# Gathers of a sparse attention loop made two steps ahead on two engines, and two copies moved to a third

### What does this kernel compute?

```python
qkv = jnp.einsum('oc,bcl->bol', qkv_w, gn(x))         # q, k, v: 4 heads of 64, 4096 tokens
blk_scores = einsum(block means of q, block means of k)  # 64 x 64 blocks of 64 tokens
_, lut = jax.lax.top_k(blk_scores, 6)                  # six key blocks for each query block
kg, vg = take(k blocks, lut), take(v blocks, lut)      # the gather
s = jnp.einsum('bhnqd,bhnkd->bhnqk', qr, kg) * scale   # 64 queries x 384 keys
p = jax.nn.softmax(s, axis=-1)
o_s = jnp.einsum('bhnqk,bhnkd->bhnqd', p, vg)
o_l = linear attention over the blocks that were not picked, then proj_lw, proj_lb
x = x + out_w @ (o_s + o_l)
```

### Which lines change?

ScalarE and VectorE make their gathers LEAD = 2 pairs ahead instead of one. Their register loads are taken out of `gather` and stand earlier in the step: on VectorE ahead of maxima, on ScalarE between store_probs and exp. ScalarE's gather is moved from the step's start to its end, behind exp. In odd steps pick 2 of both blocks (lower partitions) is copied by ScalarE and not by GpSimd: GpSimd then loads four registers and makes four copies, ScalarE loads four and makes four. TensorE's and SyncE's programs are unchanged.

```diff
+LEAD = 2
 # GpSimd
+            pool_four = [pool_regs[j] for j in (0, 1, 3, 4)]
                             for p in range(NP):
-                                pool.load(pool_regs, pair_offsets(hl, p)[:, :, 0:3])
+                                mine = 3 - p % 2
+                                regs = pool_four if p % 2 else pool_regs
+                                pool.load(regs, pair_offsets(hl, p)[:, :, 0:mine])
                                 if p >= GD:
                                     pool.wait_ge(s_o, hd * NP + (p - GD + 1))
                                     settle(pool)
-                                for j in range(6):
-                                    off = pool.snap(pool_regs[j], min_val=0, max_val=LAST)
-                                    last = pool.tensor_copy(G[p % GD][0:D, j // 3, j % 3, :],
+                                for j in range(2 * mine):
+                                    off = pool.snap(regs[j], min_val=0, max_val=LAST)
+                                    last = pool.tensor_copy(G[p % GD][0:D, j // mine, j % mine, :],
                                                             KVB[0:D, bass.ds(off, KVW)])
 # ScalarE
-            act_regs = [act.alloc_register(f"offset{k}") for k in range(2)]
+            act_regs = [act.alloc_register(f"offset{k}") for k in range(4)]
+            act_two = [act_regs[k] for k in (1, 3)]
+                            def load_offsets(p):
+                                act.load(act_regs if p % 2 else act_two, pair_offsets(hl, p)[:, :, 3 - p % 2:4])
                             def gather(p):
-                                act.load(act_regs, pair_offsets(hl, p)[:, :, 3:4])
                                 if p >= GD:
                                     act.wait_ge(s_o, hd * NP + (p - GD + 1))
                                 for blk in range(2):
-                                    off = act.snap(act_regs[blk], min_val=0, max_val=LAST)
+                                    if p % 2:
+                                        off = act.snap(act_regs[2 * blk], min_val=0, max_val=LAST)
+                                        copy(G[p % GD][0:D, blk, 2, :], KVB[0:D, bass.ds(off, KVW)])
+                                    off = act.snap(act_regs[2 * blk + 1], min_val=0, max_val=LAST)
                                     last = copy(G[p % GD][D:P, blk, 0, :], KVB[D:P, bass.ds(off, KVW)])
                                 last.then_inc(s_ga, 1)
-                            gather(0)
+                            for p in range(LEAD):
+                                load_offsets(p)
+                                gather(p)
                             for p in range(NP + 1):
-                                if p + 1 < NP:
-                                    gather(p + 1)
                                 if p >= 1:
                                     store_probs(p - 1)
+                                if p + LEAD < NP:
+                                    load_offsets(p + LEAD)
                                 if p < NP:
                                     exp(p)
+                                if p + LEAD < NP:
+                                    gather(p + LEAD)
 # VectorE
+                            def load_offsets(p):
+                                dve.load(dve_regs, pair_offsets(hl, p)[:, :, 4:6])
                             def gather(p):
-                                dve.load(dve_regs, pair_offsets(hl, p)[:, :, 4:6])
...
-                            gather(0)
+                            for p in range(LEAD):
+                                load_offsets(p)
+                                gather(p)
                             for p in range(NP):
+                                if p + LEAD < NP:
+                                    load_offsets(p + LEAD)
                                 maxima(p)
-                                if p + 1 < NP:
-                                    gather(p + 1)
+                                if p + LEAD < NP:
+                                    gather(p + LEAD)
                                 if p >= 6 and p % 4 == 2:
                                     normalise((p - 6) // 4)
```

### Where does the old version spend its time?

The page is one execution under the profiler, slowest core; times in us unless marked ns, Lnnn a source line. Parts: engine busy times, 40 slices in busy tenths (PEclk is TensorE's granted clock), DMA queues, the critical chain, the costliest instruction groups (busy, mean ns, idle before and its releaser), DMA issues.

```text
span 10206.2 us, 191259 instructions
## 1 busy us (share of the span) xinstructions
PE 8750.6 (86%) x58476; PEld 5955.0 (58%) x58476; DVE 4846.5 (47%) x11779; ACT 3512.1 (34%) x8599; POOL 3205.7 (31%) x8100
## 2 busy tenths in 40 slices
PE   8978898788987889888898888988889888898888
PEld 5555565555655556555565555656556555565555
DVE  4454444544445444554445544455444554445544
ACT  1144421444214442144421444214442144421444
POOL 2323333233332333223232233323323233232332
PEclk9966699666996669966699666996669966699666
DMA  2111121111211112121121211212112121121211
GB/s 89 58 35 28 40 79 58 36 27 42 77 58 36 27 42 76 58 37 27 45 73 58 37 27 47 71 58 38 27 49 69 58 38 27 51 67 58 40 25 55
DMA packets 828759, 497.65 MB, mean 49 GB/s; under 512 B 591312, under 2 KB 788112, under 8 KB 825424
## 3 DMA queue, kind: packets, MB, share of 16 engines
q1 hardware_dynamic: 827728, 485.16, 18.3%
HBM read 68.68 MB, written 33.55 MB: 10 GB/s over the span
## 4 chain that ended last, share of the span: by engine, by line
PE 59%; issue 21%; DVE 8%; DMA 3%; POOL 3%; ACT 2%; SPq 1%; POOLq 1%; ACTq 1%; DVEq 0%
PE PS L607 11%; PE PS L792 9%; PE PS L803 8%; PE PS L814 7%; PE PS L667 7%; DVE arena L1187 4%; DMA arena<-arena 3%; PE PS L624 3%; PE PS L756 3%; PE PS L647 3%; PE PS L881 2%; DVE arena L1100 1%; PE PS L690 1%; ACT arena L950 1%; PE PS L692 1%
## 5 line engine op out<-in xcount | busy, mean ns | idle before, releaser
L950 ACT ACTIVATE arena<-PS 128x384 f32<-128x384 f32 (+5 forms) x3552 | 1459.5, 439 | 3612.4 <-PE PS L803 1470.0
L545 POOL COPY arena<-arena 64x129 f32 x6144 | 1510.6, 288 | 1743.4 <-PE PS L814 1480.5
L792 PE MATMUL PS<-arena 64*64 64x192 f32 x8192 | 940.0, 547 | 762.9 <-issue 319.5
L607 PE MATMUL PS<-arena 128*128 128x256 f32 x6144 | 1362.0, 380 | 44.2 <-DMA arena<-arena 41.6
L607 PEld LDWEIGHTS PS<-arena 128*128 128x128 f32 x6144 | 1157.3, 189 | 270.3 <-issue 91.3
L485 POOL TENSOR_TENSOR arena<-arena 128x512 f32<-128x512 f32 x768 | 804.4, 1069 | 1491.7 <-PE PS L607 1477.2
L1100 DVE COPY arena<-PS 64x260 f32<-64x260 f32 (+2 forms) x1272 | 633.9, 514 | 1291.5 <-PE PS L607 526.7
L1308 DVE TENSOR_REDUCE SM<-PS 128x1 f32<-128x384 f32 x1024 | 570.5, 557 | 1080.4 <-PE PS L792 1080.4
L1100 DVE COPY arena<-arena 64x129 f32 x4096 | 680.2, 229 | 799.7 <-issue 799.6
L814 PEld LDWEIGHTS PS<-arena 128*64 128x64 f32 x12288 | 740.7, 220 | 328.6 <-issue 328.6
L814 PE MATMUL PS<-arena 128*64 128x65 f32 x12288 | 929.5, 323 | 0.0
(11 more groups left out here) (102 smaller groups left out, 9932.5 us busy)
## 6 DMA issues: line engine op xcount, KB each, us to landing
arena<-arena SPq DMA_DIRECT2D x1792, 128.0 KB, 3.2
arena<-arena SPq DMA_DIRECT2D x768, 144.5 KB
BUF<-in_x SPq DMA_DIRECT2D x18, 2048.0 KB, 11.4
arena<-arena SPq DMA_DIRECT2D x2048, 16.2 KB, 3.3
out<-BUF SPq DMA_DIRECT2D x64, 512.0 KB, 2.6
arena<-in_taps SPq DMA_DIRECT2D x96, 288.0 KB, 3.6
W<-in_w SPq DMA_DIRECT2D x2, 768.0 KB, 5.7
WP<-in_wp SPq DMA_DIRECT2D x1, 512.0 KB, 5.1
```

The source lines that it names most:

```text
L545: last = pool.tensor_copy(G[p % GD][0:D, j // 3, j % 3, :], KVB[0:D, bass.ds(off, KVW)])
L607: last = nc.tensor.matmul(bank(i)[:, a * 256:(a + 1) * 256], lhsT=TW[n % 2][:, a * CH + k * P:a * CH + (k + 1) * P], rhs=src[:, k // 2:k / ...
L792: last = nc.tensor.matmul(PS[D * blk:D * (blk + 1), 2 * (p % 2) + side, 0:3 * D], lhsT=(lower, upper)[side][:, cols], rhs=G[p % GD][rows, ...
L950: return nc.scalar.activation(o, i, ACT.Copy)
```

### How fast was the old version?

| | |
|---|---|
| median of 3 runs | 10221.4 us (10219.0 to 10221.4) |
| profiled execution | 10208.1 us, of it span 10206.2 |
| TensorE busy | 8750.6 us, 86% of the span |
| VectorE, ScalarE, GpSimd busy | 47%, 34%, 31% |
| mean granted TensorE clock | 0.78 of 2.4 GHz |
| all scores (line 792), transposes (803), applies (814) busy | 940.0, 921.6, 929.5 us |

### What did the forecast say?

VectorE's cycle scores, maximum, gather, scores was taken to bound the 2.99 us step. After: 15 x 5.39 + 2.2 = 83.0 for 90.5 us a head, plus 0.4 at starts, 253 us gained: 9970 us, range 9740 to 10,130.

### Faster or slower?

Faster: a run takes 5.8% less time than it did.

The changed kernel takes 9626.7 us (median of 4 runs, 9610.1 to 9634.3) beside 10221.4 us before on the same chip: ratio 0.9416, 95% interval 0.9400 to 0.9433. The profiled execution took 9631.9 us, span 9629.7, 576.5 less than before. From the first to the thirty-first transposes the 32 heads together take 2370.9 us instead of 2910.6: 540 of these us lie there, 2.47 us a step instead of 3.03; 37 lie outside of these steps.

What follows compares the result with a forecast made beforehand.

Steps and rivals of the forecast that it cites:

- The step is VectorE's cycle: Attention loop before the change: the cycle scores, maximum, gather, scores sets the step of 2.99 us, not TensorE.
- TensorE's own step, 2.53: Attention loop after: scores, transposes and apply follow without a wait, 2.53 us a step; this holds in even steps.
- The rival that the seam is TensorE's own: TensorE's 0.39 us gap before scores is its own, so a step stays 2.99 and the time 10,210; chance 0.06.
- Clock still 0.50: Sign of the forecast: TensorE's granted clock in the loop stays at 0.50 of full, 1.2 GHz.
- the other clock: Rival: without the gap the loop's clock may reach 2.4 GHz; 9780 us if up half of the time; chance 0.20.
- The rival's price: Time if the loop's clock rises: odd steps 2.53, even 2.06, giving 9590 us; 9780 if up half the time.
- Odd steps 2.86: Odd loop steps after: ScalarE's path from transposes to transposes, with a four-register load of 0.94 before exp, takes 2.86 us.
- Slow loads, 2.2 us a head: ScalarE's loads in odd steps: six times a head a slow load exposes 0.36 us, 2.2 us a head.
- VectorE's load in front of its maximum, "cost nothing": VectorE's load ahead of its maximum is covered by TensorE's transposes, apply and scores, with 0.2 us to spare.
- Moved copies, "worth nothing": Two copies moved from GpSimd to ScalarE: worth nothing on GpSimd; ScalarE's four, about 1.0 us, hidden by some 0.1.
- VectorE's copies 0.95 beside GpSimd's 1.47: Gathers running together: VectorE's four copies take 0.95 instead of 0.64 us, GpSimd's six keep 1.47; cost nothing.
- Starts of the heads: Start of each head: first transposes near 598.9 instead of 599.33, 0.4 us earlier a head.

Runs made afterwards that it cites:

- e6: The changed kernel with VectorE's part undone (load and gather one step ahead, behind its maximum), ScalarE's lead and moved copies kept; 10225 us, ratio 1.0001.
- e5: The kernel before with VectorE's part alone: load ahead of its maximum, gather two steps ahead; 9551 us, ratio 0.9343.
- e1: The kernel before, old order, plus two unused TensorE transposes a step behind the apply, where TensorE idled; 10202 us, ratio 0.9992.
- e11: The changed kernel with TensorE waiting once a step for its own apply to end before the next scores; 10199 us, ratio 0.9984.
- e8: The changed kernel with TensorE waiting three times a step for its own matmuls: behind scores, transposes and apply; 10442 us, ratio 1.0215.
- e7: The changed kernel with VectorE's register load behind its maximum again, copies still two steps ahead; 9540 us, ratio 0.9329.
- e4: The changed kernel without moved copies: GpSimd makes six and ScalarE two in every step, lead of two kept; 9553 us, ratio 0.9348.
- e12: The changed kernel with five GpSimd, three ScalarE, four VectorE copies every step, VectorE's load behind its maximum, ScalarE's behind its exponential; 9395 us, ratio 0.9196.

### Why was the prediction wrong?

- **The step is VectorE's cycle:** right. e6 keeps the cycle and gains nothing; e5 takes it alone and gains all.
- **TensorE's own step, 2.53:** right to 0.01 at the clock that it was worked out for (617.50 to 620.03). The rival that the seam is TensorE's own falls with it.
- **"Clock still 0.50": the step that failed.** I worked the whole sum out at 1.2 GHz and gave the other clock 0.20, because the linear part is busy 6.00 of 6.00 us at 0.50. That row spoke of other work, not of this loop. What ran was 1.00 throughout in 604 of 960 steps. e1 and e11 show for the loop itself that a gap of 0.36 to 0.39 us a step keeps the clock at 0.50, and that it rises without one. On this the trace agrees in part with the Trainium skill (TensorE: Matmul & The Clock Gate, Why this matters for your kernels), which asks to keep TensorE busy without a break: in the loop the clock left 0.50 only in kernels without the gap (before, e6, e8 and e11 have none of the 960 steps above it). But at 1.00 it outlasted waits of 0.52 and 1.05 us a step (786 to 800 us), and the linear part still stays at 0.50 with 4.00 of 4.00 us busy; why it does, no run here shows. The rival's price was near, 9590 if the clock was up throughout and 9780 for half of the time, but partly by luck: its steps at full clock were 2.53 and 2.06, and the medians are 2.47 and 2.28.
- **Odd steps 2.86:** mis-sized even at 0.50, 2.67. The handover to TensorE is 0.05, not 0.20: I had taken an idle time of the earlier trace rows for a handover, but there the chain goes on to the scores, not to the transposes. The load of four registers, 0.94 by the forecast, is 0.93.
- **Slow loads, 2.2 us a head:** six a head were forecast. 109 of the odd steps' loads are slow, 3.4 a head, and take 1.21 us for 0.93: 1.0 a head at most.
- **How the miss divides, as an estimate:** 15 pairs of steps a head were to take 83.0 us with slow loads. The steps that lie at 0.50 throughout take 2.70 (odd) and 2.53 (even) on the mean, slow loads among them; by these the 15 pairs would take 78.5, and they take 74.1. So 4.5 a head, 145 us, are sizes, and 4.4 a head, 140 us, the clock. With the sizes alone put right the forecast would have been near 9825, inside the range; the clock takes it out. This is worked out and not shown by a run: no kernel had the new order, no gap and a clock of 0.50.
- **VectorE's load in front of its maximum, "cost nothing":** true at 0.50. At full clock the spare of 0.2 is gone and the maximum ends the odd steps; e7 gains 0.9% by undoing it.
- **Moved copies, "worth nothing", hidden by 0.1:** four take 1.26 us and not 1.0, and at full clock they end the even steps. e4 is 0.8% faster without them (9553 for 9627).
- **VectorE's copies 0.95 beside GpSimd's 1.47:** right (0.99, 1.48). Against the Trainium skill (SBUF — State Buffer, Who interferes with whom), by which the later of the two blocks fully, GpSimd's copies that began while one of VectorE's ran took 0.291 us in the median, as the others did (the longest 0.408), and VectorE's that began while one of GpSimd's ran took 0.319 for 0.225. What I missed is that this slowdown is on the path in the old order as soon as the clock rises (e1).
- **Starts of the heads:** 0.4 us a head forecast; from TensorE's last matmul ahead of the loop to the first transposes 1.0 a head is saved on the mean (384 us in all before, 352 after).

### What carries over to other kernels?

Before taking away the wait that holds a loop, ask what TensorE's clock does once its gap is gone, and work the sum out at both clocks: the engines that were hidden at 1.2 GHz were the bound at 2.4 here. The clock without the order gave nothing (e1), and the order with a gap of the old size gave nothing either (e11). What the order is worth at 0.50 without a gap is known only by the estimate above: 12.5 of the 16.9 us saved in a head's 30 steps. A register load is as long as several copies; in this loop it did best behind the instruction whose result others wait for (e7, e12).

### What did the runs show of the hardware?

- Filling the gap with transposes that nobody reads raises the clock in the loop (0.50 to 0.86, e1), and a single wait of 0.36 us a step holds it at 0.50 while TensorE is busy 34.53 of 40 us (780 to 820, e11). Once at 1.00, it stayed there over 14 us in which TensorE was busy 8.80 (the change, 786 to 800).
- A load takes 0.23 to 0.25 us a register on ScalarE, VectorE and GpSimd alike (two 0.49, four 0.93 and 0.99, six 1.41), and begins with the issue of the instruction in front of it, not at its end.
- ScalarE's copies to one half of the partitions follow each other after 0.22 us (two in 0.51); four that change halves take 1.26, 0.31 apart.
